# Two softmax buffers instead of three, three transposed buffers instead of two, and an earlier place for a load, in a channel attention

## The chip, the cores and the metric

The kernel runs on one core of a Trainium2 chip. The metric is the time of one execution on the device in microseconds (us); the lower, the better. The core has five engines with an instruction stream each: TensorE (PE; its weight loads are shown as PEld), VectorE (DVE), ScalarE (ACT), GpSimd (POOL) and SyncE (SP, which here issues DMAs). They run in parallel, each in its own order, and wait for one another on semaphores that count up.

## The reference, cut to what matters

The program computes four layers one after the other on x of shape (8, 256, 512): an attention over a context, a channel attention, a transformer block with two attentions and an MLP, and a recurrent block. The change touches the second layer alone. There the 512 features are the positions and the 256 tokens the channels (`z1ss` is x, `u1ss` the context); 16 heads of 64:

```python
h = einsum('od,bdl->bol', Wq_list[i], z1ss[:, :, s:e]) + einsum('od,bdl->bol', Wi_list[i], u1ss[:, :, s:e])
q, k, v = split(concatenate(chunks, axis=2), 3, axis=1)      # each (8, 16, 64, 512)
score = einsum('bndi,bndj->bnij', q + r_w_bias, k) * SCALE   # 512 x 512 for each batch and head
prob = softmax(score, axis=-1)
attn_vec = einsum('bnij,bndj->bndi', prob, v)
x = einsum('od,bdl->bol', Wo, attn_vec) + bo + z1ss
return (x - mean(x, axis=1)) * rsqrt(var(x, axis=1) + LN_EPS)
```

So for each of 8 batches and 16 heads a 512 x 512 matrix of probabilities is made, and then has to be turned, so that the position summed over lies on the partitions for the last product with v.

## The kernel before, in words

`channel_attention` works on couples of head pairs. A **batch** b in the code is one of the 8 batches for one of 4 couples, so there are 32 (BATCHES); a **unit** n is one pair of heads of it, 64 in all (UNITS), two to a batch. A unit has four **tiles** t of 128 rows of the score matrices of its two heads. For a tile these steps follow one another, each on its own engine:

- TensorE, `score` (L668): the scores of both heads into PSUM, one of two banks by turns (t % 2). It waits until the exponentials of the tile two before are done.
- VectorE, `tops` (L1047): the row maxima.
- ScalarE, `exponentials` (L863): exp into a buffer `pr` in SBUF, with the row sums; two instructions, one for each head.
- VectorE, `invert` (L1053, L1055): the reciprocal of the sums.
- ScalarE, `make_shares` (L873): pr times the reciprocal, rounded to 16 bits, into a buffer `share`; two instructions.
- VectorE, `take_rest` (L1063): what the rounding left over, also 16 bits, into the same buffer; it reads pr and share.
- SyncE, `turn` (L552): one DMA that transposes the tile's share buffer into half of a buffer `shareT`; a shareT buffer holds two tiles, half a unit. It waits for take_rest, and for the product that last read the shareT buffer.
- TensorE, `mix` (L684): half a unit of shareT times v.

Three buffers of pr and of share are used in turn (TILES = 3, `slot`), and two of shareT (TURNED = 2). The waits at L861 and L871 keep a buffer until its readers are done: the exponentials of a tile wait until take_rest of the tile three before is done, the shares until the transposition of the tile three before has landed. A transposition waits at L551 until the mixing product two halves back is done.

The order on every engine is written out by hand, unit by unit; `for n in range(-1, UNITS)` treats even and odd n apart. Pass n makes the softmax of unit n + 1 and the mixing product of unit n. In an even pass TensorE runs scores 0 and 1, the output product of the batch before (`output`, L703), score 2, mix, score 3, the queries and keys of unit n + 2, mix, and the first half of the next batch's values. In an odd pass it runs scores 0 and 1, the other half of the values, score 2, queries, score 3, mix, keys, mix. ScalarE runs, in both, the exponentials of tiles 0 and 1, shares 0, exponentials 2, shares 1, exponentials 3, shares 2, shares 3, with the rounding of queries, keys and values between; at the end it rounds the mixed product (`round_output`, o_hi, L880), from which VectorE takes the rest (`split_output`, o_lo, L1093), and in an odd pass the next inputs (`round_inputs`, L831). `output` waits for o_lo. VectorE's order is seen in L1154 to L1208.

SyncE issues, for each pass n, the four transpositions of unit n + 1, and between them, at fixed places, loads of weights and, in even passes, the next batch's z and c (`load_zu`, L543, two DMAs of 512 KB). `load_zu` first waits until GpSimd has split the rows that lie in the buffer (x_lo, L987). Its data are rounded by `round_inputs` at the end of the odd pass. SyncE issues in order: an instruction that waits holds up those behind it.

Of the kernel before, what the change touches and what calls it, by code (L numbers as in the profile page):

```python
# [409 lines left out]
def channel_attention(nc, semaphores, z, c, w_qk, w_v, w_o, bo, q_bias, out, ahead, here, following, w_after):  # L410
# [14 lines left out]
    TURNED, TILES = 2, 3  # L425
    MIX_ORDER = ((0, 2), (1, 1), (0, 1), (1, 0), (0, 0))
    with ExitStack() as ctx:
# [24 lines left out]
        pr = [sb(f"pr{u}", [P, 2, FEAT]) for u in range(TILES)]  # L452


        share = [sb(f"share{u}", [P, 2, 2, FEAT], F16) for u in range(TILES)]

        shareT = [sb(f"shareT{u}", [P, 2, 2, QT, 2, P], F16) for u in range(TURNED)]
# [52 lines left out]
        def slot(n, t):  # L510

            return (QT * n + t) % TILES
# [16 lines left out]
        def _(sp):  # L529
# [18 lines left out]
            def turn(n, t):  # L548
                sp.wait_ge(rest_by_dve, 2 * tiles(n, t))
                half = 2 * n + t // 2  # L550
                after(sp, mixed, 2 * (half - TURNED + 1))  # L551
                sp.dma_start_transpose(shareT[half % TURNED][:, :, :, :, t % 2, :].rearrange("p h a m i -> p (h a m) i"),  # L552
                                       share[slot(n, t)][:, :, :, :].rearrange("p h a j -> p (h a j)")).then_inc(turned[t], 16)
# [21 lines left out]
            for n in range(UNITS - 1):  # L575
                b = n // 2
                turn(n + 1, 0)
                turn(n + 1, 1)
# [11 lines left out]
                if n % 2 == 0 and b + 2 < BATCHES:  # L590
                    load_zu(b + 2)
# [17 lines left out]
        def _(pe):  # L609
# [63 lines left out]
            def mix(n, half):  # L673
# [5 lines left out]
                source, values_of = shareT[(2 * n + half) % TURNED], v[n // 2 % 2]  # L679
# [122 lines left out]
        def _(act):  # L802
# [54 lines left out]
            def exponentials(n, t):  # L857
# [3 lines left out]
                after(act, rest_by_dve, 2 * (tiles(n, t) - TILES))  # L861
                for h in range(2):
                    act.activation(pr[slot(n, t)][:, h, :], ps_s[:, t % 2, h, :], ACT.Exp, bias=top[:, t, h:h + 1],  # L863
                                   accum_out=mass[:, t, h:h + 1]).then_inc(exped, 1)

            def make_shares(n, t):
# [4 lines left out]
                after(act, turned[(t - TILES) % QT], 16 * ((QT * n + t - TILES) // QT + 1))  # L871
                for h in range(2):
                    act.activation(share[slot(n, t)][:, h, 0, :], pr[slot(n, t)][:, h, :], ACT.Copy, scale=inv[:, t, h:h + 1]).then_inc(share_by_act, 1)  # L873
# [155 lines left out]
        def _(dve):  # L1029
# [27 lines left out]
            def take_rest(n, t):  # L1057
# [3 lines left out]
                for h in range(2):  # L1061
                    dve.wait_ge(share_by_act, 2 * (QT * n + t) + h + 1)
                    dve.scalar_tensor_tensor(out=share[slot(n, t)][:, h, 1, :], in0=pr[slot(n, t)][:, h, :], scalar=inv[:, t, h:h + 1],  # L1063
                                             in1=share[slot(n, t)][:, h, 0, :], op0=ALU.mult, op1=ALU.subtract).then_inc(rest_by_dve, 1)
# [2529 lines left out]
```

## Time and profile before

| | |
|---|---|
| median of three runs | 3515.2 us (3514.82 to 3520.36) |
| profiled execution | 3520.36 us, span of its profile 3518.6 us |
| busy: PE, PEld, DVE, ACT, POOL | 93%, 74%, 72%, 56%, 43% of the span |
| the transpositions, L552 | 256, from 229.5 to 1439.8 us |
| loads of z and c (`ahead_piece<-x`, `<-in_c`) | 512 KB each, median 4.3 and 5.0 us to landing |
| loads of w_v (`ahead_xn`, `ahead_rows<-in_L_w_v`) | 512 KB each, median 4.9 and 5.6 us to landing |

The profile is of one execution. A busy share says how long an engine had something in hand, not whether anybody waited for it; therefore the waits matter. In a timeline each row is an instruction (or a few merged into one, then with their number) with its start, its length, its engine and line, and in brackets how long the engine was idle before it and what ended that. "To landing" is the time from the start of a DMA's issue to its data's arrival. A row of SyncE's queue (SPq) is the time that an issue took, not that of the transfer. The channel attention runs from about 200 to 1480 us of the span.

### The profile page before, as it was taken

The page shows a single profiled execution, that of the slowest core. Times are in us where ns is not written, and L with a number is a line of the kernel's source. Part 1 is how long each engine was busy: PE and PEld are TensorE (multiplying, and loading weights), DVE is VectorE, ACT ScalarE, POOL GpSimd, SP SyncE. Part 2 cuts the span into 40 slices and gives each one's busy share as a digit, 9 for nine tenths or more (in the row PEclk, how much of TensorE's full clock was granted, in tenths as well). Part 3 has the DMA queues.
Part 4 walks back from the last instruction along what each step waited for, and adds up shares of the span by engine and source line. Part 5 has one row for each costly group of instructions (what it writes and reads, how often), then busy time and mean ns, then how long its engine had stood idle before and what let it go on. Part 6 is the DMA issues. An engine that isn't in the chain of part 4 may idle for free. (4 is left out here: it accounts for less than half of the span.)

```text
span 3518.6 us, 64821 instructions
## 1 busy us (share of the span) xinstructions
PE 3266.7 (93%) x25550; PEld 2595.7 (74%) x25550; DVE 2541.7 (72%) x3255; ACT 1984.5 (56%) x4517; POOL 1518.4 (43%) x944
## 2 busy tenths in 40 slices
PE   8989999999999999789999998899988899999978
PEld 6868888888888888578877886799975555565534
DVE  2468888878888888577778777655536777787776
ACT  2147777777777777466777676555532333333312
POOL 2212222222222222046656666455545566776753
PEclk9989999999999999899999999899998999999988
DMA  3357676766776655500021111200040000000000
GB/s 127 124 159 153 144 149 144 167 150 144 151 168 145 132 134 131 174 16 32 31 77 57 43 43 52 94 25 25 19 140 10 13 19 19 1 19 19 13 18 13
DMA packets 628904, 289.81 MB, mean 82 GB/s; under 512 B 548865, under 2 KB 567297, under 8 KB 628609
## 3 DMA queue, kind: packets, MB, share of 16 engines
q1 hardware_dynamic: 626432, 281.58, 31.6%
q8 instruction: 198, 3.24, 0.4%
q10 hardware_dynamic: 2176, 4.19, 0.3%
q14 instruction: 98, 0.80, 0.1%
HBM read 126.34 MB, written 25.17 MB: 43 GB/s over the span
## 5 line engine op out<-in xcount | busy, mean ns | idle before, releaser
L1502 POOL TENSOR_TENSOR tok_pr<-tok_pr,tok_ma 128x1024 f32<-128x1024 f32 x128 | 305.8, 2414 | 266.6 <-DVE tok_pr L1887 266.6
L2867 POOL TENSOR_TENSOR rec_rs<-rec_sE,rec_rT 128x1024 f32<-128x1024 f32 x128 | 316.6, 2474 | 232.3 <-DVE rec_sE L3378 183.6
L863 ACT ACTIVATE l_pr<-l_ps_s,l_top 128x512 f32<-128x512 f32 x512 | 348.0, 691 | 100.8 <-DVE l_top L1047 99.5
L1063 DVE SCALAR_TENSOR_TENSOR l_share<-l_pr,l_inv,l_share 128x512 f16<-128x512 f32 x512 | 364.7, 754 | 15.2 <-ACT l_share L873 15.2
L873 ACT ACTIVATE l_share<-l_pr,l_inv 128x512 f16<-128x512 f32 x512 | 342.0, 721 | 54.9 <-DVE l_inv L1055 37.0
L1047 DVE TENSOR_REDUCE l_top<-l_ps_s 128x2 f32<-128x1024 f32 x256 | 306.1, 1216 | 54.6 <-PE l_ps_s L668 54.6
L684 PE MATMUL l_ps_c<-l_shareT,l_v 128*64 128x256 f16 x5120 | 306.9, 275 | 5.4 <-DVE l_o_lo L1093 5.4
L684 PEld LDWEIGHTS l_ps_c<-l_shareT,l_v 128*64 128x64 bf16 x5120 | 272.0, 110 | 39.6 <-issue 30.9
L3378 DVE TENSOR_TENSOR_SCAN rec_sE<-rec_wE,rec_ps_v 128x1024 f32<-128x1024 f32 x128 | 292.6, 2286 | 4.4
L1000 POOL CAST l_v<-l_v_rest 128x512 bf16<-128x512 f32 x64 | 39.0, 610 | 580.5 <-DVE l_v_rest L1071 580.5
L1762 ACT ACTIVATE tok_pr<-tok_pr,tok_shift 128x256 f32<-128x256 f32 x512 | 254.6, 500 | 11.6 <-DVE tok_shift L1895 10.9
L987 POOL TENSOR_TENSOR l_x_lo<-ahead_piece,l_x_hi 128x1024 fp32r<-128x1024 f32 x63 | 149.2, 2388 | 257.2 <-ACT l_x_hi L831 257.2
L1895 DVE TENSOR_REDUCE tok_shift<-tok_pr 128x4 f32<-128x1024 f32 x128 | 155.5, 1216 | 49.7 <-POOL tok_pr L1502 48.5
L3375 DVE TENSOR_TENSOR rec_ps_v<-rec_ps_v,rec_kT 128x1024 f32<-128x1024 f32 x128 | 156.4, 1222 | 37.9 <-ACT rec_kT L3229 27.7
L1887 DVE TENSOR_TENSOR tok_pr<-tok_ps_s,tok_mk 128x1024 f32<-128x1024 f32 x128 | 155.6, 1216 | 6.4 <-PE tok_ps_s L1585 6.4
L1596 PE MATMUL tok_ps_t<-tok_ident,tok_pr 128*128 128x128 f32 x1024 | 139.4, 280 | 17.5 <-DVE tok_pT L1900 11.4
L2426 DVE TENSOR_SCALAR ahead_piece<-ahead_piece 128x512 f32<-128x512 f32 x64 | 35.9, 561 | 161.7 <-ACT ahead_piece L2300 161.7
L615 PE MATMUL l_ps_a<-l_x_hi,l_w_lo 128*128 128x256 f32 x504 | 152.0, 302 | 0.0
L1596 PEld LDWEIGHTS tok_ps_t<-tok_ident,tok_pr 128*128 128x128 f32 x1024 | 114.5, 143 | 46.9 <-issue 28.6
L615 PE MATMUL l_ps_b<-l_x_hi,l_w_lo 128*128 128x256 f32 x504 | 147.1, 292 | 0.0
L2243 PE MATMUL mlp_ps_h<-mlp_ln_hi,mlp_w_hi 128*128 128x256 f32 x512 | 143.2, 280 | 0.0
L615 PE MATMUL l_ps_a<-l_x_hi,l_w_hi 128*128 128x256 f32 x504 | 143.1, 284 | 0.0
(530 smaller groups left out, 9787.3 us busy)
## 6 DMA issues: line engine op xcount, KB each, us to landing
ahead_piece<-x SPq DMA_DIRECT2D x32, 512.0 KB, 4.3
ahead_piece<-in_c SPq DMA_DIRECT2D x32, 512.0 KB, 5.0
ahead_rows<-x SPq DMA_DIRECT2D x21, 512.0 KB, 3.7
x<-tok_xb SPq DMA_DIRECT2D x16, 512.0 KB, 2.8
ahead_piece<-in_L_w_qk SPq DMA_DIRECT2D x14, 512.0 KB, 6.2
l_xt<-in_xT SPq DMA_DIRECT2D x8, 512.0 KB, 6.0
l_ct<-in_cT SPq DMA_DIRECT2D x8, 512.0 KB, 6.9
l_xn<-in_x SPq DMA_DIRECT2D x8, 512.0 KB, 4.6
```

The lines of the kernel that those rows point to most:

```text
L615: mm = pe.matmul(bank[:, where], a[w][:, part, half * SLOTS + s, :], x[:, s, where], start=(s == 0 and a is w_lo), stop=(s == SLOTS - 1 an ...
L684: mm = pe.matmul(ps_c[own(h), half * TOK:(half + 1) * TOK], values_of[piece][:, m, (n % 2) * P + h * DH:(n % 2) * P + (h + 1) * DH], sourc ...
L863: act.activation(pr[slot(n, t)][:, h, :], ps_s[:, t % 2, h, :], ACT.Exp, bias=top[:, t, h:h + 1], accum_out=mass[:, t, h:h + 1]).then_inc( ...
L873: act.activation(share[slot(n, t)][:, h, 0, :], pr[slot(n, t)][:, h, :], ACT.Copy, scale=inv[:, t, h:h + 1]).then_inc(share_by_act, 1)
L1047: dve.tensor_reduce(top[:, t, :], ps_s[:, t % 2, :, :], AXIS.X, ALU.max, negate=True).then_inc(topped, 1)
L1063: dve.scalar_tensor_tensor(out=share[slot(n, t)][:, h, 1, :], in0=pr[slot(n, t)][:, h, :], scalar=inv[:, t, h:h + 1], in1=share[slot(n, t) ...
L1502: pool.tensor_tensor(tile, tile, ma[u][:, :, :].rearrange("p t k -> p (t k)").unsqueeze(1).to_broadcast([P, 2, TT * TOK]), ALU.add).then_i ...
L1596: mm = pe.transpose(ps_t[:, i, t, m * P:(m + 1) * P], pr[n % RING][:, i, m, t * P:(t + 1) * P], ident[:, :])
L1762: ins = act.activation(tile, tile, ACT.Exp, bias=shift[n % RING][:, i, m:m + 1], accum_out=mass[n // 2 % 2][:, m, n % 2 * 2 + i:n % 2 * 2 ...
L2867: pool.tensor_tensor(rs[j % 2][:, :, :], sE[j % 2][:, :, :], rT[s][:, :, :], ALU.mult).then_inc(rs_made, 1)
L3375: dve.tensor_tensor(ps_v[j % 2][:, :, :], ps_v[j % 2][:, :, :], kT[s][:, :, 0:TOK], ALU.mult).then_inc(kv_made, 1)
L3378: dve.tensor_tensor_scan(sE[j % 2][:, :, :].rearrange("p c t -> p (c t)"), wE[s][:, :, :].rearrange("p c t -> p (c t)"), ps_v[j % 2][:, :, ...
```

## The change

TILES and TURNED go. pr and share get two buffers each, chosen by t % 2; shareT gets three (RING). One pr buffer takes 4 KB of each partition, one share buffer 4 KB, one shareT buffer 8 KB, so the memory stays the same. The exponentials now wait for take_rest of the tile two before (`most(*before(n, t))`), the shares for the landing of the tile two before, and a transposition for the mixing product three halves back. `load_zu` moves from behind the transposition of tile 3 to behind that of tile 0.

```diff
--- before.py
+++ after.py
@@ -422,7 +422,7 @@
     UNITS = 2 * BATCHES
     FINAL = BATCHES - BATCH
     EARLY = 5
-    TURNED, TILES = 2, 3
+    RING = 3
     MIX_ORDER = ((0, 2), (1, 1), (0, 1), (1, 0), (0, 0))
     with ExitStack() as ctx:
         def sb(name, shape, dtype=F32):
@@ -449,12 +449,12 @@
 
         v = [[sb(f"v{u}_{i}", [P, QT, 2 * P], BF16) for i in range(3)] for u in range(2)]
         v_rest = sb("v_rest", [P, 2, 2 * P])
-        pr = [sb(f"pr{u}", [P, 2, FEAT]) for u in range(TILES)]
-
-
-        share = [sb(f"share{u}", [P, 2, 2, FEAT], F16) for u in range(TILES)]
-
-        shareT = [sb(f"shareT{u}", [P, 2, 2, QT, 2, P], F16) for u in range(TURNED)]
+        pr = [sb(f"pr{u}", [P, 2, FEAT]) for u in range(2)]
+
+
+        share = [sb(f"share{u}", [P, 2, 2, FEAT], F16) for u in range(2)]
+
+        shareT = [sb(f"shareT{u}", [P, 2, 2, QT, 2, P], F16) for u in range(RING)]
         top, mass, inv = (sb(n, [P, QT, 2]) for n in ("top", "mass", "inv"))
         o_hi, o_lo = ([sb(f"o_{n}{u}", [P, FEAT], F32R) for u in range(2)] for n in ("hi", "lo"))
 
@@ -507,9 +507,13 @@
 
             return QT * n + t + 1
 
-        def slot(n, t):
-
-            return (QT * n + t) % TILES
+        def most(n, t):
+
+            return 2 * tiles(n, t)
+
+        def before(n, t):
+
+            return (n, t - 2) if t > 1 else (n - 1, t + 2)
 
         def own(h):
             return slice(h * DH, (h + 1) * DH)
@@ -546,11 +550,11 @@
                     sp.dma_start(zu[:, src * CT:(src + 1) * CT, :], batch_rows(a, b % BATCH)).then_inc(zu_loaded, 16)
 
             def turn(n, t):
-                sp.wait_ge(rest_by_dve, 2 * tiles(n, t))
+                sp.wait_ge(rest_by_dve, most(n, t))
                 half = 2 * n + t // 2
-                after(sp, mixed, 2 * (half - TURNED + 1))
-                sp.dma_start_transpose(shareT[half % TURNED][:, :, :, :, t % 2, :].rearrange("p h a m i -> p (h a m) i"),
-                                       share[slot(n, t)][:, :, :, :].rearrange("p h a j -> p (h a j)")).then_inc(turned[t], 16)
+                after(sp, mixed, 2 * (half - RING + 1))
+                sp.dma_start_transpose(shareT[half % RING][:, :, :, :, t % 2, :].rearrange("p h a m i -> p (h a m) i"),
+                                       share[t % 2][:, :, :, :].rearrange("p h a j -> p (h a j)")).then_inc(turned[t], 16)
 
             def store(n, signal):
                 sp.wait_ge(normed, n + 1)
@@ -575,6 +579,8 @@
             for n in range(UNITS - 1):
                 b = n // 2
                 turn(n + 1, 0)
+                if n % 2 == 0 and b + 2 < BATCHES:
+                    load_zu(b + 2)
                 turn(n + 1, 1)
                 if n % 2 == 0 and b % BATCH == 2 and b + BATCH < BATCHES:
                     load_wv(b // BATCH + 1, 0)
@@ -587,8 +593,6 @@
                     if b > BATCH:
                         load_w(2 * (b // BATCH) + 2)
                 turn(n + 1, 3)
-                if n % 2 == 0 and b + 2 < BATCHES:
-                    load_zu(b + 2)
                 if n == UNITS - 2:
                     for k in range(2):
                         store(k, (first_stored, batch1_stored)[k])
@@ -676,7 +680,7 @@
                 if half == 0:
                     pe.wait_ge(v_kept, 2 * (n // 2) + 2)
                     after(pe, o_split, n)
-                source, values_of = shareT[(2 * n + half) % TURNED], v[n // 2 % 2]
+                source, values_of = shareT[(2 * n + half) % RING], v[n // 2 % 2]
                 for m in range(QT):
                     for part, piece in MIX_ORDER:
                         for h in range(2):
@@ -858,9 +862,9 @@
                 if n >= UNITS:
                     return
                 act.wait_ge(topped, tiles(n, t))
-                after(act, rest_by_dve, 2 * (tiles(n, t) - TILES))
+                after(act, rest_by_dve, most(*before(n, t)))
                 for h in range(2):
-                    act.activation(pr[slot(n, t)][:, h, :], ps_s[:, t % 2, h, :], ACT.Exp, bias=top[:, t, h:h + 1],
+                    act.activation(pr[t % 2][:, h, :], ps_s[:, t % 2, h, :], ACT.Exp, bias=top[:, t, h:h + 1],
                                    accum_out=mass[:, t, h:h + 1]).then_inc(exped, 1)
 
             def make_shares(n, t):
@@ -868,9 +872,9 @@
                 if n >= UNITS:
                     return
                 act.wait_ge(inverted, tiles(n, t))
-                after(act, turned[(t - TILES) % QT], 16 * ((QT * n + t - TILES) // QT + 1))
+                after(act, turned[(t + 2) % QT], 16 * (n + t // 2))
                 for h in range(2):
-                    act.activation(share[slot(n, t)][:, h, 0, :], pr[slot(n, t)][:, h, :], ACT.Copy, scale=inv[:, t, h:h + 1]).then_inc(share_by_act, 1)
+                    act.activation(share[t % 2][:, h, 0, :], pr[t % 2][:, h, :], ACT.Copy, scale=inv[:, t, h:h + 1]).then_inc(share_by_act, 1)
 
             def round_output(n):
                 if n < 0:
@@ -1060,8 +1064,8 @@
                     return
                 for h in range(2):
                     dve.wait_ge(share_by_act, 2 * (QT * n + t) + h + 1)
-                    dve.scalar_tensor_tensor(out=share[slot(n, t)][:, h, 1, :], in0=pr[slot(n, t)][:, h, :], scalar=inv[:, t, h:h + 1],
-                                             in1=share[slot(n, t)][:, h, 0, :], op0=ALU.mult, op1=ALU.subtract).then_inc(rest_by_dve, 1)
+                    dve.scalar_tensor_tensor(out=share[t % 2][:, h, 1, :], in0=pr[t % 2][:, h, :], scalar=inv[:, t, h:h + 1],
+                                             in1=share[t % 2][:, h, 0, :], op0=ALU.mult, op1=ALU.subtract).then_inc(rest_by_dve, 1)
 
             def rest_values(b, half):
                 if b >= BATCHES:
```

On TensorE, VectorE, ScalarE and GpSimd the instructions stand in the same order as before. On SyncE the load moves. First SyncE before, at the end of unit 0 and in unit 1; `l1_share` and `l1_shareT` carry the number of the buffer, `ahead_piece1` is where z (`x1`) and c land:

```order
L552 DMA_TRANSPOSE l1_shareT1<-l1_share2 128x16x128
L552 DMA_TRANSPOSE l1_shareT1<-l1_share0 128x16x128
L552 DMA_TRANSPOSE l1_shareT0<-l1_share1 128x16x128
L552 DMA_TRANSPOSE l1_shareT0<-l1_share2 128x16x128
L552 DMA_TRANSPOSE l1_shareT1<-l1_share0 128x16x128
L552 DMA_TRANSPOSE l1_shareT1<-l1_share1 128x16x128
L546 DMA ahead_piece1<-x1 128x2x512
L546 DMA ahead_piece1<-in_c 128x2x512
```

And the same place of SyncE after the change:

```order
L556 DMA_TRANSPOSE l1_shareT1<-l1_share0 128x16x128
L556 DMA_TRANSPOSE l1_shareT1<-l1_share1 128x16x128
L556 DMA_TRANSPOSE l1_shareT2<-l1_share0 128x16x128
L550 DMA ahead_piece1<-x1 128x2x512
L550 DMA ahead_piece1<-in_c 128x2x512
L556 DMA_TRANSPOSE l1_shareT2<-l1_share1 128x16x128
L556 DMA_TRANSPOSE l1_shareT0<-l1_share0 128x16x128
L556 DMA_TRANSPOSE l1_shareT0<-l1_share1 128x16x128
```

The two loads now stand between the transpositions of tiles 0 and 1 of the unit, share buffers come round after two tiles instead of three, and a shareT buffer after three halves instead of two.

ScalarE before, the softmax of one unit in an even pass (`l1_pr` is written by the exponentials, `l1_share` by the shares):

```order
L863 ACTIVATE l1_pr2,l1_mass<-l1_ps_s,l1_top 128x512 x2
L863 ACTIVATE l1_pr0,l1_mass<-l1_ps_s,l1_top 128x512 x2
L873 ACTIVATE l1_share2<-l1_pr2,l1_inv 128x512 x2
L863 ACTIVATE l1_pr1,l1_mass<-l1_ps_s,l1_top 128x512 x2
L873 ACTIVATE l1_share0<-l1_pr0,l1_inv 128x512 x2
L863 ACTIVATE l1_pr2,l1_mass<-l1_ps_s,l1_top 128x512 x2
L841 ACTIVATE l1_q_hi0<-l1_ps_a,l1_qb 128x512
L873 ACTIVATE l1_share1<-l1_pr1,l1_inv 128x512 x2
L847 ACTIVATE l1_k_hi0<-l1_ps_b 128x512
```

And ScalarE after, at the same place:

```order
L867 ACTIVATE l1_pr0,l1_mass<-l1_ps_s,l1_top 128x512 x2
L867 ACTIVATE l1_pr1,l1_mass<-l1_ps_s,l1_top 128x512 x2
L877 ACTIVATE l1_share0<-l1_pr0,l1_inv 128x512 x2
L867 ACTIVATE l1_pr0,l1_mass<-l1_ps_s,l1_top 128x512 x2
L877 ACTIVATE l1_share1<-l1_pr1,l1_inv 128x512 x2
L867 ACTIVATE l1_pr1,l1_mass<-l1_ps_s,l1_top 128x512 x2
L845 ACTIVATE l1_q_hi0<-l1_ps_a,l1_qb 128x512
L877 ACTIVATE l1_share0<-l1_pr0,l1_inv 128x512 x2
L851 ACTIVATE l1_k_hi0<-l1_ps_b 128x512
```

Nothing moved in this order. The buffers differ: the exponentials of tile 2, the fourth row, now write the pr buffer of tile 0 instead of a third one.

## Rows read from the trace of the kernel before

**Rows 1.** Windows, 400:1200; PE, PEld, DVE, ACT, POOL busy; clock; DMA share; GB/s

```profile
400.00:1200.00 800.00, 787.31 (x7711) 680.97 (x7712) 670.96 (x1080) 609.08 (x1254) 191.19 (x133) 1.00 0.69 150
```

**Rows 2.** Waits of PE and PEld, 400:1200: total us, times, longest

```profile
PE l_ps_a L703 <- DVE l_o_lo L1093: 7.4, 8, 2.4
...
PEld l_ps_a L703 <- DVE l_o_lo L1093: 16.0, 21, 2.8
```

**Rows 3.** Waits of SyncE's queue, 400 to 1200

```profile
SPq L504 <- PE l_ps_c L684: 338.4, 83, 10.1
```

**Rows 4.** Timeline of ScalarE, even pass: start, us; idle time in brackets

```profile
699.53 0.69 ACT L863 ACTIVATE l_pr<-l_ps_s,l_top 128x512 f32<-128x512 f32 x1 [0.39 <-DVE l_top L1047]
...
700.88 1.33 ACT L873 ACTIVATE l_share<-l_pr,l_inv 128x512 f16<-128x512 f32 x2
...
706.34 1.33 ACT L873 ACTIVATE l_share<-l_pr,l_inv 128x512 f16<-128x512 f32 x2
...
711.19 0.60 ACT L854 ACTIVATE l_v<-l_ps_d 128x512 bf16<-128x512 f32 x1 [2.41 <-PE l_ps_d L654]
...
713.68 0.69 ACT L863 ACTIVATE l_pr<-l_ps_s,l_top 128x512 f32<-128x512 f32 x1 [1.89 <-DVE l_top L1047]
...
750.71 0.69 ACT L863 ACTIVATE l_pr<-l_ps_s,l_top 128x512 f32<-128x512 f32 x1 [1.89 <-DVE l_top L1047]
```

**Rows 5.** Timeline of VectorE, odd pass

```profile
718.15 1.39 DVE L1063 SCALAR_TENSOR_TENSOR l_share<-l_pr,l_inv,l_share 128x512 f16<-128x512 f32 x2
...
722.74 1.40 DVE L1063 SCALAR_TENSOR_TENSOR l_share<-l_pr,l_inv,l_share 128x512 f16<-128x512 f32 x2
...
728.97 0.69 DVE L1093 SCALAR_TENSOR_TENSOR l_o_lo<-l_ps_c,l_o_hi 128x512 fp32r<-128x512 f32 x1
```

**Rows 6.** Timeline of TensorE, odd pass

```profile
715.71 0.50 PE L668 MATMUL l_ps_s<-l_k_hi,l_q_lo 64*128 64x512 f32 x2
...
729.79 0.50 PE L703 MATMUL l_ps_a<-l_o_hi,l_wo_lo 128*128 128x512 f32 x1
```

**Rows 7.** Timeline of ScalarE, odd pass

```profile
718.06 0.71 ACT L863 ACTIVATE l_pr<-l_ps_s,l_top 128x512 f32<-128x512 f32 x1
...
720.34 1.33 ACT L873 ACTIVATE l_share<-l_pr,l_inv 128x512 f16<-128x512 f32 x2
...
726.88 1.34 ACT L873 ACTIVATE l_share<-l_pr,l_inv 128x512 f16<-128x512 f32 x2 [0.28 <-DMA l_shareT<-l_share]
```

**Rows 8.** Timeline of VectorE, even pass

```profile
699.68 1.39 DVE L1063 SCALAR_TENSOR_TENSOR l_share<-l_pr,l_inv,l_share 128x512 f16<-128x512 f32 x2
...
707.09 1.41 DVE L1063 SCALAR_TENSOR_TENSOR l_share<-l_pr,l_inv,l_share 128x512 f16<-128x512 f32 x2
...
711.82 0.69 DVE L1071 TENSOR_TENSOR l_v_rest<-l_ps_d,l_v 128x512 f32<-128x512 f32 x1 [2.31 <-ACT l_v L854]
```

**Rows 9.** Landings (400:1200; of 634.04; of 935.18) and SyncE's timeline there

```profile
DMA to landing us min/median/max: 3.6/3.9/9.8
...
631.36 0.60 SPq L537 DMA_DIRECT2D ahead_xn<-in_L_w_v  x1
...
634.04 3.05 SPq L552 DMA_TRANSPOSE l_shareT<-l_share  x1
...
DMA to landing us min/median/max: 5.1/5.1/5.1
...
933.87 0.57 SPq L537 DMA_DIRECT2D ahead_xn<-in_L_w_v  x1
...
935.18 5.22 SPq L552 DMA_TRANSPOSE l_shareT<-l_share  x1
...
DMA to landing us min/median/max: 8.1/8.1/8.1
```

**Rows 10.** Timelines of GpSimd and SyncE, even pass

```profile
692.81 4.74 POOL L987 TENSOR_TENSOR l_x_lo<-ahead_piece,l_x_hi 128x1024 fp32r<-128x1024 f32 x2 [7.90 <-ACT l_x_hi L831]
...
701.10 1.76 SPq L552 DMA_TRANSPOSE l_shareT<-l_share  x1
```


## The prediction

> **What bounds the kernel now.** I read the busy times by stretch first: in 400 to 1200 us, deep in the channel attention, TensorE is busy 787.3 of 800 us at a granted clock of 1.00 [rows 1]. So this stage is TensorE's, only some 13 us in 800 are left to win, and what makes TensorE wait longer is paid in full. The waits say where it waits: at L703, the output product, for VectorE's o_lo (L1093), 7.4 us with TensorE idle, 16.0 us counted at the weight load [rows 2]. SyncE's queue waits far longer, 338.4 us for the mixing product to release a shareT buffer [rows 3], but that is a queue, and costs time only where somebody waits for a transposition.
>
> I then followed one batch, two units, from about 694 to 731, and looked at others to see that they repeat. A batch takes 37.0 us: the first exponentials of an odd pass stand at 713.68, those of the next at 750.71 [rows 4]. It has two halves. In the even pass (unit n even; its softmax is that of n+1) ScalarE has room: it sits idle 2.41 us at 711.19 until the values product is done [rows 4]. In the odd pass it has none: o_lo starts at 728.97 and takes 0.69 [rows 5], and TensorE's output starts at 729.79 [rows 6], 0.13 us after o_lo's end. A delay of the even pass has a cover; one of the odd pass reaches TensorE at once.
>
> **The change, part by part.** Nothing is added to or removed from TensorE, VectorE, ScalarE or GpSimd, and 256 transpositions stay 256. What changes are three waits and a place in SyncE's queue.
>
> *The third shareT.* A transposition now waits for the mixing product three halves back. Today that product holds back the first transposition of the odd pass, and the last pair of shares starts at 726.88 after 0.28 us of waiting for its landing [rows 7]. Taking that away gives ScalarE at most those 0.28 us there.
>
> *The exponentials wait for the rest two tiles back instead of three.* Tile 2 overwrites the pr that take_rest of tile 0 reads.
> Odd pass: rest 0 runs from 718.15 for 1.39, to 719.54 [rows 5]; exp 2 was at 718.06 [rows 7] and goes to 719.6, +1.5. The shares of tile 1 came 2.28 after exp 2, at 720.34 [rows 7], now about 721.9. A rest ends about 2.16 after its shares start (706.34 to 707.09 + 1.41) [rows 4, 8], so rest 1 could end at 724.0; VectorE, in its own order, reached it at 722.74 and ended it at 724.14 [rows 5] anyway. So rest 1 does not move. Exp 3 must now follow it: 724.15; then, at 1.35 for exponentials or shares (699.53 to 700.88) [rows 4], shares 2 at 725.5, k_hi at 726.9 (its keys product is over by then, as today k_hi stands ahead of 726.88), shares 3 free to start at 727.4, against 726.88.
>
> *The shares wait for the landing two tiles back.* Shares 3 overwrite the buffer of tile 1, so they wait for rest 1 (724.14) plus a landing. Undisturbed that takes 3.9 us, the median of 170, the least 3.6 [rows 9]: 728.05. That is later than 727.4, so it ends last: +1.2 us on 726.88 (0.9 with a landing of 3.6; 1.6 if a hand-over of 0.4, as the idle time before 699.53, comes on top [rows 4]). Rest 3, o_hi and o_lo hang on these shares, TensorE on o_lo. **Term A: 1.2 us for each of 31 odd passes, 37 us.** Behind the waiting shares ScalarE also holds the rounding of the next inputs and the next exponentials; they move by the same 1.2, and so does the even pass.
>
> *The even pass, before the load is counted.* Rest 0 ends at 699.68 + 1.39 = 701.07 [rows 8]; exp 2 goes from 699.53 to 701.1, shares 1 from 700.88 to 702.45 [rows 4], rest 1 ends at 702.45 + 2.16 = 704.6, and with 3.9 its transposition would land at 708.5. Shares 3 would then start at 708.5 instead of 706.34 [rows 4]. From their start it is 2.16 to the end of rest 3, 0.7 for o_lo [rows 5], and 1.86 from v_rest at 711.82 to exp 0 at 713.68 [rows 4, 8]: exp 0 at 713.2, earlier than today's 713.68, which hangs on TensorE. The 2.41 us of idle time hides it: cost nothing.
>
> *The load of the next z and c goes ahead of tile 1's transposition.* It moves past three transpositions. Its own wait, for GpSimd's x_lo, is met at 692.81 + 4.74 = 697.55, before tile 0's transposition is issued at 701.10 [rows 10], so it does not hold SyncE by waiting; and nobody waits for the load today. But it puts two DMAs of 512 KB on the DMA engines at about 702.9 (701.10 + 1.76 [rows 10]), 1.7 us before tile 1's transposition. That has happened in this trace with other loads of the same size. A transposition issued 1.3 us after the first of two loads (935.18 against 933.87) landed after 8.1 us; one issued 2.7 us after (634.04 against 631.36) after 5.1 [rows 9]. Ours lies between; I take the middle, 6.6, so a landing at 711.2 (709.7 to 712.7 by the ends). Shares 3 start then, exp 0 at 711.2 + 4.72 = 715.9, its two halves are done 1.35 later, at 717.3, and only then may TensorE start the score product of tile 2, which it started at 715.71 [rows 6]. **Term B: 1.6 us (0.1 to 3.1) for each of 30 batches that load, 48 us.** The odd chain starts from there, so B adds to A.
>
> A rule speaks for a smaller B. The Trainium skill (DMA: Bandwidth & Descriptors, "Where 436 GB/s comes from") puts the limit from HBM to one core at about 358 GB/s. By it the two loads take an estimated 2.9 us, our transposition would wait 1.2 and land 5.1 after its issue, B would be 0.1 and the sum about that of A alone. The trace does not agree: by the same reckoning the transposition at 935.18 would have landed after 5.5, and took 8.1 [rows 9].
>
> **Sum.** 37 + 48 = 85 us. The profiled execution took 3520.4 us (span 3518.6), which gives 3605; the median of the three runs is 3515.2, 5 us lower, and on it I forecast 3600 us.
>
> **Rivals.**
> - *The load is hidden (A alone).* If tile 1's transposition lands by 709.7, after 5.1 as the one at 634.04 [rows 9], the even pass stays under its cover and 37 us remain: 3552. For it: the load is only a megabyte, and 1.7 us ahead. Against: 8.1 us at a distance of 1.3.
> - *Both waits are covered (the change does not bite).* Two buffers would be as good as three, if the landing came within 2.7 us of rest 1 in the odd pass (726.88 less 724.14 [rows 5, 7]); 3515. Against it stands that no landing of 170 was under 3.6 [rows 9].
>  The Trainium skill advises two buffers to overlap a DMA with compute (Trainium Kernel Development and Optimization, Best Practices); by that two would do, but the row's 3.6 speaks against it here.
> - *Faster.* The transpositions no longer wait for the mixing product (338.4 us of SyncE's queue [rows 3]); if shares 3 of the odd pass then started earlier than today, o_lo would too, and TensorE would win back what it waits there: 7.4 us per 21 batches, 11 us over 31, up to 35 by the weight load's 16.0 + 7.4 [rows 2]; some 3500. It decides if rest 1 ended by about 722.9 (726.88 less 3.9), but VectorE begins it at 722.74 [rows 5].
> - *SyncE's queue clogs.* Behind the load the issue itself lasted 5.22 us at 935.18 [rows 9] instead of 1.76; the transpositions of tiles 2 and 3 stand behind it, and the next unit's shares 0 and 1 now wait for these. Then each batch pays both upper ends, 1.6 and 3.1: 50 + 93 = 143 us, 3658. It decides if transpositions behind the load land after 8 us or more.
>
> **How the numbers follow.** Forecast case 0.57, load hidden 0.23, clogged queue 0.12, nothing 0.05, faster 0.03. The bounds of the terms run from 3515 + 28 (A at 0.9, B at 0) to 3658; with a little left out at each end the range is 3540 to 3645. A change of under 0.2% (7 us) cannot be told from none with this kernel. Slower by more: the first three cases, 0.92; same 0.05; faster 0.03.
>
> **What would show it right or wrong.** Right: in the profile after, ScalarE's exponentials of tile 2 wait for VectorE's rest in every unit; the shares' wait for the transposition grows from a few tenths to one or several us per unit; a batch takes about 39.8 us instead of 37.0; TensorE's wait for o_lo rises by about 1.2 us a batch, and a new wait for the exponentials stands before the odd pass's score product of tile 2, about 1.6 us; SyncE's wait for the mixing product is gone; transpositions issued after the load land after 5 to 8 us. The other stages do not move. Wrong: if those late landings are there but TensorE does not wait at that score product, B is mis-sized; if o_lo is not later against TensorE, A falls. A forecast off by more than the range would mean a wait that I have not seen, most likely in SyncE's queue, or that the clock falls when TensorE pauses; at today's pauses of up to 2.8 us [rows 2] it is 1.00 [rows 1].

## The result and the profile after

The changed kernel takes 3636.2 us, the median of four runs (3626.89 to 3648.37), beside 3515.5 of the kernel before (four runs, 3514.82 to 3520.36). The ratio of the times is 1.0342, with a 95% interval of 1.0306 to 1.0379: 121 us more. The profiled execution after took 3641.64 us with a span of 3639.8 (before 3518.6), so the two profiles differ by the same 121 us.

All of it arises in the channel attention. This row of a line's summary gives the issues of the transpositions: count, nanoseconds of one (least, median, most), first and last start in us. First before, then after:

```profile
L552 SPq DMA_TRANSPOSE l_shareT<-l_share x256: 1315/1658/8066, 229.5 to 1439.8; - x128
```

```profile
L556 SPq DMA_TRANSPOSE l_shareT<-l_share x256: 1317/1630/8239, 228.2 to 1564.8; - x128
```

The first transposition stands within 1.3 us of where it stood, the last is 125.0 us later, 4 us more than the whole program. The stages behind it moved, but lost nothing.

In the window that [rows 1] shows of before, TensorE had 787.31 us of work; now it has this (columns as there):

```profile
400.00:1200.00 800.00, 730.41 (x6870) 631.99 (x6867) 589.58 (x957) 531.92 (x1110) 165.67 (x116) 0.96 0.64 134
```

6870 products instead of 7711 in the same 800 us, and the granted clock is no longer 1.00 but 0.96. The waits of TensorE and ScalarE in that window (total us, times, longest) say where the rest went:

```profile
ACT l_pr L867 <- DVE l_share L1067: 117.4, 74, 2.6
...
ACT l_share L877 <- DMA l_shareT<-l_share: 80.5, 38, 4.9
...
PE l_ps_s L672 <- ACT l_pr L867: 46.2, 19, 4.4
...
PE l_ps_a L707 <- DVE l_o_lo L1097: 17.3, 19, 2.6
```

The last row answers to the 7.4 of [rows 2]. The one above it is new and the larger: once a batch the score product waits for the exponentials, 2.4 us on the mean. On ScalarE the exponentials wait for the rest 74 times, twice a pass (tiles 2 and 3), a wait that is not in the list of before, and the shares wait for a landing once a pass, each time at tile 3, 80.5 us in all. That last kind was, in the waits of the kernel before,

```profile
ACT l_share L873 <- DMA l_shareT<-l_share: 14.1, 21, 2.2
```

SyncE's wait for the mixing product [rows 3] is gone from the list; its queue now waits for VectorE's rest alone.

One batch shows the new chain in order of time. SyncE in the even pass, and the landing of the transposition at 758.71:

```profile
757.14 0.57 SPq L550 DMA_DIRECT2D ahead_piece<-x  x1
757.76 0.46 SPq L550 DMA_DIRECT2D ahead_piece<-in_c  x1
758.71 4.64 SPq L556 DMA_TRANSPOSE l_shareT<-l_share  x1
```

```profile
DMA to landing us min/median/max: 8.2/8.2/8.2
```

ScalarE in the same stretch:

```profile
755.17 0.69 ACT L867 ACTIVATE l_pr<-l_ps_s,l_top 128x512 f32<-128x512 f32 x1 [2.04 <-DVE l_share L1067]
...
767.00 1.34 ACT L877 ACTIVATE l_share<-l_pr,l_inv 128x512 f16<-128x512 f32 x2 [4.49 <-DMA l_shareT<-l_share]
...
771.53 0.69 ACT L867 ACTIVATE l_pr<-l_ps_s,l_top 128x512 f32<-128x512 f32 x1 [2.23 <-DVE l_top L1051]
```

and TensorE behind it:

```profile
773.03 0.79 PE L672 MATMUL l_ps_s<-l_k_hi,l_q_lo 64*128 64x512 f32 x2 [3.25 <-ACT l_pr L867]
...
779.46 0.50 PE L672 MATMUL l_ps_s<-l_k_hi,l_q_lo 64*128 64x512 f32 x2
```

Tile 1's transposition, issued 1.57 us behind the first load, lands at 758.71 + 8.2 = 766.9; the shares of tile 3 start at 767.00; the next pass's first exponentials at 771.53; and TensorE, out of work at 769.8, gets its score product of tile 2 at 773.03. Its next score product stands at 779.46, 6.43 us later. Before, that distance was 3.93, and the reason for the difference is in the granted clock (third column from the end) of the stretches at the pause, behind it and later:

```profile
768.00:772.00 4.00, 1.78 (x16) 1.57 (x14) 4.00 (x6) 1.77 (x4) 1.49 (x2) 0.99 0.50 113
772.00:778.00 6.00, 4.97 (x22) 4.22 (x23) 4.17 (x9) 4.37 (x12) 0.28 (x1) 0.50 0.06 12
778.00:784.00 6.00, 6.00 (x67) 5.26 (x67) 3.58 (x7) 3.01 (x7) 1.77 (x2) 0.94 0.40 90
```

After the pause the granted clock is 0.50 for some six us, the lower of the two levels, and the first score product lasts 0.79 us instead of 0.50. The Trainium skill (TensorE: Matmul & The Clock Gate, Part 1) tells of these two levels, 1.2 GHz after idling and 2.4 GHz under work; the trace agrees, with 0.50 and 1.00.

To compare kernels I cut each batch at three points of TensorE's timeline: the output product, the odd pass's score product of tile 2 (S2), and that of tile 3 (S3). Means in us over the batches wholly in 400 to 1200 us (e1 to e8 are the experiments below):

| | batches | period | output to S2 | S2 to S3 | S3 to output | idle before S2 | idle before output |
|---|---|---|---|---|---|---|---|
| before | 20 | 37.73 | 23.15 | 3.93 | 10.64 | 0.19 | 0.37 |
| after | 18 | 42.32 | 25.46 | 5.33 | 11.53 | 2.44 | 0.92 |
| e1 | 19 | 39.11 | 23.36 | 4.01 | 11.75 | 0.31 | 0.80 |
| e2 | 20 | 37.76 | 23.15 | 3.93 | 10.67 | 0.19 | 0.41 |
| e3 | 19 | 41.34 | 25.23 | 3.94 | 12.17 | 0.14 | 1.39 |
| e4 | 20 | 38.35 | 23.18 | 3.93 | 11.23 | 0.22 | 0.42 |
| e5 | 19 | 39.46 | 23.38 | 4.01 | 12.07 | 0.33 | 0.94 |
| e6 | 20 | 39.66 | 23.93 | 4.09 | 11.64 | 0.72 | 0.91 |
| e7 | 19 | 40.75 | 25.15 | 4.02 | 11.58 | 0.92 | 0.81 |
| e8 | 19 | 40.22 | 23.31 | 3.93 | 12.97 | 0.04 | 0.41 |

After against before, a batch is 4.59 us longer: 2.31 before S2 (the late landing), 1.40 from S2 to S3 (the clock), 0.89 from S3 to the output (the last shares of the odd pass). The clock's part is uneven: 14 of the 18 batches have an S2 to S3 of 5.37 to 6.56, four have 3.93 to 3.97. The four are those with the shortest pauses before S2, 1.04 to 1.24 us; the 14 had 1.92 to 4.39. The length alone does not decide it: behind a pause of 1.94 us in e5 the stretch took 3.93. In 1200 to 1440 us the granted clock is 0.99, as in the kernel before. The time also differs from run to run: the five runs, the profiled one included, took 3626.9, 3629.8, 3641.6, 3642.6 and 3648.4 us at mean granted clocks of 0.968, 0.967, 0.963, 0.965 and 0.963.

### The profile page after: what moved, and what is told of

Same layout as the page of the kernel before. It is cut to its first block and busy times, and to the rows that moved or that the text cites. A ratio compares the mean times of both kernels' runs of the same rounds, so it can differ in the third digit from the quotient of the medians.

```text
span 3639.8 us, 64821 instructions
## 1 busy us (share of the span) xinstructions
PE 3296.4 (91%) x25550; PEld 2621.8 (72%) x25550; DVE 2530.1 (70%) x3255; ACT 1972.3 (54%) x4517; POOL 1516.9 (42%) x944
## 5 line engine op out<-in xcount | busy, mean ns | idle before, releaser
L672 PE MATMUL l_ps_s<-l_k_hi,l_q_lo 64*128 64x512 f32 x512 | 125.8, 483 | 90.1 <-ACT l_pr L867 73.3
L1057 DVE TENSOR_TENSOR l_inv<-l_mass,l_inverse_unit 128x2 f32<-128x2 f32 x256 | 96.1, 375 | 120.5 <-ACT l_pr L867 120.5
L619 PE MATMUL l_ps_a<-l_x_hi,l_w_lo 128*128 128x256 f32 x504 | 163.4, 324 | 0.0
L619 PE MATMUL l_ps_a<-l_x_lo,l_w_hi 128*128 128x256 f32 x504 | 153.3, 304 | 0.0
L619 PE MATMUL l_ps_a<-l_x_hi,l_w_hi 128*128 128x256 f32 x504 | 152.6, 303 | 0.0
```

Of the source, the lines that this page charges most:

```text
L619: mm = pe.matmul(bank[:, where], a[w][:, part, half * SLOTS + s, :], x[:, s, where], start=(s == 0 and a is w_lo), stop=(s == SLOTS - 1 an ...
```

## The experiments

The theory was that the sum of the prediction holds with one term more: the late last shares of the odd pass (A), the late transposition behind the load (B), and a lower clock after the pause that B makes. The rivals were that the load harms by itself, and that the shorter rings alone cost it all. For e1 to e4 the kernel before stood at 3514.94 us in the same job, for e5 to e8 at 3516.99. The experiments on the kernel before have a count of their own for each ring: TURNED for shareT, PRS for pr, SHARES for share.

**e1: the rings alone.** The buffers of the changed kernel, the load in its old place.

```diff
-    TURNED, TILES = 2, 3
+    TURNED, PRS, SHARES = 3, 2, 2
```

> The changed buffers (two of pr, two of share, three of shareT), with the load of z and c left in its old place behind the transposition of tile 3. My theory: term B is the load's, so it goes whole; the even pass's shares 3 wait for an undisturbed landing of 3.6 to 3.9 us and stay under the cover, TensorE does not pause at the odd pass's score product of tile 2, and its clock stays at 1.00. Left is term A, 1.2 us for each of 31 odd passes: about 3552 us (3540 to 3565), TensorE's wait for o_lo up by some 1 us a batch. Rival (the two-tile waits themselves are the price, the load only shows it): within 20 us of the changed kernel's 3636.

Measured: 3559.43 us (3555.19 to 3562.6), ratio 1.0126 (1.0109 to 1.0143). The window and the waits in 400 to 1200 us:

```profile
400.00:1200.00 800.00, 765.42 (x7471) 662.82 (x7470) 646.31 (x1040) 580.15 (x1206) 184.61 (x129) 1.00 0.65 145
```

```profile
ACT l_share L873 <- DMA l_shareT<-l_share: 20.4, 24, 2.5
...
PE l_ps_a L703 <- DVE l_o_lo L1093: 15.9, 20, 3.1
```

The clock is back at 1.00, the wait at the score product has nearly gone, and the wait for o_lo stays. The rival, within 20 us of 3636, falls. A is thus 44.5 us, or 1.44 for each of 31 passes. Since the changed kernel differs from e1 only in the place of the load, that place costs the other 77 us (3636.2 less 3559.4).

**e2: the load alone.** The kernel before, with the load where the change puts it.

```diff
                 turn(n + 1, 0)
+                if n % 2 == 0 and b + 2 < BATCHES:
+                    load_zu(b + 2)
                 turn(n + 1, 1)
...
                 turn(n + 1, 3)
-                if n % 2 == 0 and b + 2 < BATCHES:
-                    load_zu(b + 2)
```

> The kernel before with one edit: the load of z and c stands behind the transposition of tile 0. My theory: the transposition of tile 1 lands late here too (6.5 to 8.5 us after its issue), but with three share buffers the shares of tile 3 wait for tile 0's, which is ahead of the load, and the next unit's shares 0 have time; so no change, 3515 us, within 0.2% (7 us). Rival (a load among the transpositions costs by itself, by blocking SyncE's queue): slower by 20 us or more.

Measured: 3515.11 us, ratio 1.0002 (0.9992 to 1.0011): no change. The window of 400 to 1200 us is that of before but for 0.7 us of TensorE; behind it ScalarE's wait for a landing:

```profile
400.00:1200.00 800.00, 786.64 (x7704) 680.27 (x7705) 670.81 (x1079) 607.10 (x1251) 191.24 (x133) 1.00 0.73 151
```

```profile
ACT l_share L873 <- DMA l_shareT<-l_share: 15.3, 22, 2.3
```

Yet the transposition behind the load lands late here too, after 8.0 us on the mean of the 30, later than in the changed kernel. With the three-deep rings hardly anybody waits for it: the shares' wait is 15.3 us against 14.1. The late landing is real and here free; it costs where the shares wait for the landing two tiles back.

**e4: two pr buffers alone.** The kernel before with PRS = 2 and the other counts as they were.

```diff
-    TURNED, TILES = 2, 3
+    TURNED, PRS, SHARES = 2, 2, 3
```

> The kernel before with pr buffers two instead of three, and nothing else (three share buffers, two of shareT, the load in its old place): the exponentials' wait alone. My theory: in the odd pass exponentials 2 and 3 are held up by the rests two tiles back, shares 3 can start at about 727.4 instead of 726.88 in the batch that the prediction follows, +0.5 us for each of 31 odd passes: 3531 us (3520 to 3540). Rival (the landing is what counts, the exponentials' wait is hidden): 3515, within 0.2%.

Measured: 3535.31 us (3530.71 to 3538.38), ratio 1.0062 (1.0045 to 1.008). ScalarE's waits in 400 to 1200 us:

```profile
ACT l_pr L863 <- DVE l_share L1063: 114.3, 81, 2.0
...
ACT l_share L873 <- DMA l_shareT<-l_share: 2.6, 3, 1.5
```

The exponentials wait for the rest twice a pass (tiles 2 and 3) nearly everywhere, the shares for hardly any landing. The period grows by 0.62, nearly all of it between S3 and the output. So 20 of A's 44 us come from pr. The Trainium skill (Trainium Kernel Development and Optimization, Best Practices) advises two buffers to overlap a DMA with compute; here two pr buffers alone cost 20 us, with no DMA in their reuse, and the changed rings together 44.

**e8: two share buffers alone.** The kernel before with three pr, two share and two shareT.

```diff
-    TURNED, TILES = 2, 3
+    TURNED, PRS, SHARES = 2, 3, 2
```

> The kernel before with share buffers two instead of three, and nothing else (three of pr, two of shareT, the load in its old place): the shares' wait for the landing two tiles back, without the third shareT. My theory: a transposition still waits for the mixing product two halves back, so in the odd pass tile 0's and 1's are issued at 723.0 and 724.4 in the batch that the prediction follows, tile 1's lands at 728.7, and shares 3 start there instead of at 726.88: +1.9 us for each of 31 odd passes, 3574 us (3560 to 3590). Against the changed buffers with the load in its old place (3559) that says what the third shareT buys. Rival (the third shareT buys nothing): within 8 us of 3559.

Measured: 3596.5 us (3595.41 to 3597.01), ratio 1.0224 (1.0207 to 1.0241). This missed: 22 us over the middle of what was expected, 6.5 over its upper end. The ordinary batches, those that take 37.02 to 37.14 us before, came out as expected: 13 of the 14 take 38.84 to 39.02, where 1.9 us more was expected. But the theory had counted every batch as such a one, and those in which ScalarE also rounds new weights (L811) and their neighbours took 2.5 to 5.1 us more than before in 400 to 1200 us. One of them, in the timelines: SyncE's queue, with the landing of the transposition of 511.24 behind it, then ScalarE, then TensorE.

```profile
500.84 0.49 SPq L546 DMA_DIRECT2D ahead_piece<-in_c  x1
511.24 4.75 SPq L552 DMA_TRANSPOSE l_shareT<-l_share  x2
```

```profile
DMA to landing us min/median/max: 5.4/5.4/5.4
```

```profile
516.77 1.33 ACT L873 ACTIVATE l_share<-l_pr,l_inv 128x512 f16<-128x512 f32 x2 [4.61 <-DMA l_shareT<-l_share]
```

```profile
521.01 0.80 PE L668 MATMUL l_ps_s<-l_k_hi,l_q_lo 64*128 64x512 f32 x2 [4.53 <-issue]
```

The transposition of tile 0 is not issued before the mixing product has given its shareT free, a wait of 9.8 us; it lands at 516.64, and until then the shares of tile 2, which need tile 0's buffer, stand 4.61 us on ScalarE with the rounding of weights and keys behind them. TensorE pauses 4.53, and its clock falls here too:

```profile
519.00:526.00 7.00, 4.99 (x17) 3.71 (x18) 6.10 (x7) 6.13 (x13) 3.74 (x2) 0.51 0.89 220
```

How much of the 22 us is the clock's was not separated. With three shareT buffers (e1, which has two pr buffers besides) the whole is at 3559. So the third shareT, which looked worth 0.3 us a pass in the kernel before, is worth about 37 us (35 against the kernel before of each job) as soon as share has only two: it pays for the change's own damage.

**e3: TensorE kept busy before S2, eight products.** The changed kernel, and before the odd pass's score product of tile 2 eight products of 128x128 into a bank that is free there, whose result nobody reads.

```diff
+                        if n > 0:
+                            pe.wait_ge(v_rested, 2 * b + 1)
+                            for _ in range(8):
+                                pe.matmul(ps_d[:, 0:P], mean_of[:, :], mean_of[:, :], start=True, stop=True)
                     score(n + 1, 2)
```

> The changed kernel with eight extra 128x128 products of a constant matrix on TensorE, into a bank that nobody reads, right before the score product of tile 2 in odd passes, where TensorE pauses 2.2 to 3.3 us in the changed kernel. My theory: part of the changed kernel's time is TensorE running at half its granted clock for some us after that pause (0.96 granted over 400 to 1200 us instead of 1.00); the products fill the pause, the clock stays up, and 1.2 to 1.7 us a batch come back: about 3590 us (3580 to 3605). Rival (the pauses alone are the price, ScalarE and VectorE set the pace and a slower TensorE is hidden behind them): no gain, 3630 to 3650.

Measured: 3624.38 us (3621.57 to 3629.0), ratio 1.0319 (1.0302 to 1.0336), an interval that overlaps with that of the changed kernel. This missed, and so did its rival. The clock did what was expected, 1.00 in 400 to 1200 us and an S2 to S3 of 3.94. But the products were too many, as the timelines of ScalarE and of TensorE show:

```profile
714.70 0.68 ACT L867 ACTIVATE l_pr<-l_ps_s,l_top 128x512 f32<-128x512 f32 x1
```

```profile
715.14 1.95 PE L788 MATMUL l_ps_d<-l_mean_of 128*128 128x128 f32 x16
717.02 0.50 PE L668 MATMUL l_ps_s<-l_k_hi,l_q_lo 64*128 64x512 f32 x2
```

The second exponential of tile 0 is over at 715.38, and the score product that waited for it starts only at 717.02, behind the 1.95 us of added products. VectorE takes the maxima of that tile 2 ahead of the rest of tile 0, for which the exponentials of tile 2 wait, so these came late as well:

```profile
720.95 0.69 ACT L867 ACTIVATE l_pr<-l_ps_s,l_top 128x512 f32<-128x512 f32 x1 [2.44 <-DVE l_share L1067]
```

The products thus held up the softmax itself; in the table the loss stands behind S3 (12.17 us to the output, 11.58 in e7 below).

**e7: the same with four products.** To halve that.

```diff
-                            for _ in range(8):
+                            for _ in range(4):
```

> The changed kernel with four extra 128x128 products on TensorE before the odd pass's score product of tile 2 (a pause of about 2.4 us in the changed kernel, of which they take 1 us), where the earlier run had eight and these sometimes held up the score product themselves. My theory: the stretch from that score product to the next is 5.3 us a batch in the changed kernel because TensorE runs at half its clock after the pause, 3.9 with the clock up; about 1 us a batch of it reaches the end: 3636 - 25 = 3611 us (3600 to 3622), granted clock 1.00. Rival (the slow stretch is hidden): 3630 to 3645. If four products do not keep the clock up, no change either, and the granted clock tells that apart.

Measured: 3616.4 us (3615.2 to 3619.03), ratio 1.0283 (1.0265 to 1.03), within what was expected and below the interval of the changed kernel. The window and ScalarE's wait for a landing in 400 to 1200 us, and the issues of the transpositions:

```profile
400.00:1200.00 800.00, 754.07 (x7317) 652.53 (x7316) 612.56 (x993) 554.69 (x1157) 177.07 (x122) 1.00 0.66 141
```

```profile
ACT l_share L877 <- DMA l_shareT<-l_share: 75.4, 38, 4.9
```

```profile
L552 SPq DMA_TRANSPOSE l_shareT<-l_share x256: 1317/1624/8648, 226.9 to 1538.2; - x128
```

The shares wait as long as in the changed kernel, 75.4 against 80.5 us, so the delay itself is untouched; the clock is at 1.00 on the mean of the window, and S2 to S3 at 4.02. Useless work on the engine that bounds the stage makes the program 20 us faster. In the profiled executions the last transposition is issued 26.6 us earlier (1538.2 for 1564.8). The cuts say the same: over the 30 batches from 283 us on, S2 to S3 adds up to 31.0 us above 3.93 each in the changed kernel and to 4.8 in e7, 26.2 us less, while output to S2 adds up to 766.0 and 766.8, no gain. It is the clock's stretch alone that became shorter.

**e5: the load one transposition later.** The rings of the change, the load behind tile 1's transposition instead of ahead of it.

```diff
                 turn(n + 1, 0)
-                if n % 2 == 0 and b + 2 < BATCHES:
-                    load_zu(b + 2)
                 turn(n + 1, 1)
+                if n % 2 == 0 and b + 2 < BATCHES:
+                    load_zu(b + 2)
```

> The changed kernel with the load of z and c moved by one place, behind the transposition of tile 1 instead of before it. My theory: what term B costs is not the load among the transpositions but that it lies ahead of the one that the shares of tile 3 wait for. Now it lies ahead of tile 2's, for which the next unit's shares 0 wait; these come some 11 us after that transposition is issued, and a landing of 5.5 to 7 us is done by then. So the time is that of the kernel with the load in its old place, 3559 us (3550 to 3570), no pause at the odd pass's score product, clock 1.00. Rival (any load between the transpositions clogs SyncE's queue): 3590 or more.

Measured: 3570.93 us (3568.55 to 3573.2), ratio 1.0154 (1.0137 to 1.0171); 1 us outside of what was expected of the theory, far from the rival's. The window and ScalarE's wait for a landing in 400 to 1200 us:

```profile
400.00:1200.00 800.00, 758.83 (x7393) 656.56 (x7393) 640.60 (x1030) 576.13 (x1199) 184.40 (x128) 1.00 0.67 144
```

```profile
ACT l_share L873 <- DMA l_shareT<-l_share: 32.1, 32, 2.7
```

One place in SyncE's queue, between one transposition and the next, is worth 65 us of the 77. The same bytes, one transposition later, cost 12 us over e1, whose source was not followed up; what costs the rest is that they lie ahead of the one transposition whose landing is on the chain.

**e6: half of the load.** The rings of the change, z in the new place and c in the old one.

```diff
                 turn(n + 1, 0)
+                if n % 2 == 0 and b + 2 < BATCHES:
+                    load_zu(b + 2, (0,))
                 turn(n + 1, 1)
...
                 turn(n + 1, 3)
                 if n % 2 == 0 and b + 2 < BATCHES:
-                    load_zu(b + 2)
+                    load_zu(b + 2, (1,))
```

> The changed kernel with half of the load (z) in the new place, behind the transposition of tile 0, and the other half (c) in the old one. My theory: what the load costs is its length on the DMA engines: two DMAs made the transposition behind them land 6.9 us after its issue on the mean, against 3.7 undisturbed; one should make it about 5.3, which is 0.3 us beyond what the even pass hides; no pause long enough to slow TensorE's clock: 3559 + 30 x 0.3 = 3568 us (3555 to 3585). Rival (the place in the queue counts, not the length): 3620 or more.

Measured: 3573.87 us (3571.23 to 3577.61), ratio 1.0158 (1.0141 to 1.0175), as expected. The waits of ScalarE and TensorE in 400 to 1200 us:

```profile
ACT l_share L875 <- DMA l_shareT<-l_share: 43.5, 37, 3.0
...
PE l_ps_s L670 <- ACT l_pr L865: 14.2, 12, 2.1
```

With 512 KB ahead of the transposition the delay is mostly covered: 14.4 us over e1, where a megabyte costs 77, the clock's 27 among them. That fits a cover being used up, not a price for each byte: the half costs a fifth.

No version beat the kernel before. Three buffers of everything would need 8 KB more of each partition than either kernel uses; it was not tried.

## Why the prediction was right, and where it was off

The direction, the two terms and the chains behind them were as forecast; the size was not. 3636.2 lies in the range, but nearer to the clogged queue's 3658 than to the forecast's 3600: a third term is in it that the sum did not have. It helps to place the last transposition of the profiled executions of before, e1, e7 and after, at 1439.8, 1484.6, 1538.2 and 1564.8 us; here is the row of e1:

```profile
L552 SPq DMA_TRANSPOSE l_shareT<-l_share x256: 1317/1623/8338, 227.2 to 1484.6; - x128
```

From before to e1 is A, 44.8 us; from e1 to e7 the late landing, 53.6; from e7 to after the clock, 26.6. Together 125.0, of which the end of the program shows 121. The two terms of the sum are thus 98 us for the forecast's 85. (e7 separates the last two only about: a batch of its 19 still has an S2 to S3 of 5.43.)

- **Term A: forecast 1.2 us for a pass, measured 1.44.** The mechanism held: exponentials wait for the rest, the shares of tile 3 for a landing, 0.5 to 0.9 us in 16 of 19 odd passes of the changed kernel (the sum had 728.05 less 727.4, 0.65), and TensorE for o_lo, though that wait rose by 0.55 us a batch (0.92 for 0.37) and not by 1.2. For the batch that the prediction followed the sum was even a little large: in e4 the 14 ordinary batches take 0.5 us more than before (37.54 to 37.73 for 37.02 to 37.14), which is the 727.4 less 726.88 of [rows 7], and in e1 most take 1.0 more (eight of them 37.97 to 38.07). What was small is the count of every pass as an ordinary one: batches in which new weights are loaded or rounded cost more, in e1 41.72 for 38.60 us before or 40.61 for 37.14. That the two errors partly cancel in the 44 us is luck.
- **Term B: forecast 1.6 us for a batch and 48 in all, measured 1.8 and 54, without the clock.** The landing behind the load was taken as 6.6 us, between the two of [rows 9]; it was 6.9 on the mean of 30 (5.4 to 8.6). By the prediction's own steps that is 1.9. The rest of the chain fits to a few tenths: from shares 3 to the next pass's exponentials 4.53 us for 4.72, from there to the score product 1.50 for 1.35.
- **The clock: forecast to stay at 1.00, cost 0; measured about 20 us (e7 against after), 27 between the two profiles.** This is the step that failed. The prediction saw the pause of TensorE coming, in its place (1.6 us, measured 2.4), and charged only its length. It leant on today's pauses of up to 2.8 us at a clock of 1.00 [rows 1, 2]. But that 1.00 is a mean over 800 us, and the longest pause of TensorE in it was in fact followed by a fall; in the kernel before, the output product at 1183.36 and the window from 1183 us on read

```profile
1183.36 0.80 PE L703 MATMUL l_ps_a<-l_o_hi,l_wo_lo 128*128 128x512 f32 x1 [2.38 <-DVE l_o_lo L1093]
```

```profile
1183.00:1187.00 4.00, 3.64 (x9) 2.89 (x10) 3.24 (x5) 3.70 (x9) 3.70 (x2) 0.57 0.58 131
```

The first product takes 0.80 us there, where [rows 6] has 0.50, and the granted clock is 0.57 over four us: the trace at hand spoke against the step. The prediction named a fall of the clock only as a reason for a miss beyond the range.
- **The even pass is covered without the load: right but for 0.2 us.** In e1 the idle time before S2 is 0.31 us for 0.19, and output to S2 takes 23.36 for 23.15.
- **The third shareT gains at most 0.28 us in the odd pass: not run by itself in the kernel before, and not the whole of its worth.** e8 shows about 37 us beside two share buffers.
- **The rival that the load is hidden, 3552:** it fell. By the Trainium skill's limit of 358 GB/s (DMA: Bandwidth & Descriptors, "Where 436 GB/s comes from") B would have been 0.1 us a batch; a landing after 6.9 us and 54 us between e1 and e7 speak against it, and the measurement decides.
- **The rival that SyncE's queue clogs, 3658:** near in time, but its mechanism is not there. In the changed kernel the shares waited 38 times for a landing in 400 to 1200 us, once a pass and each time at tile 3; a wait at shares 0 and 1 of the next unit, which the rival needs, would have been a second one in a pass. Landings of 8 us or more, from which it was to decide, were 4 of 30. The time came near it by the clock.
- **Both waits covered, or faster:** fell. SyncE's 338.4 us of waiting for the mixing product [rows 3] went away and gave TensorE nothing.

## What to carry to other kernels

The depth of a ring is the latency that it can hide: to shorten one, follow the reuse of its slot through every step until it is free again, the landing of a DMA included, and to lengthen another helps only where somebody waited for it. A load can cost nearly 2% by standing one place earlier in a queue, if the transfer behind it is on the chain (e5), and nothing where that transfer has slack (e2). And where a change makes the engine that bounds the stage pause, ask what its clock does afterwards, and look for the answer in a window of a few us behind the longest pause of the trace at hand: a mean over the stage hides it. Last, before a cost of one batch is multiplied by the number of batches, look at how many of them are like it.

## What the runs showed of the hardware

- A pause of TensorE of 3.25 us was followed by some 6 us at a granted clock of 0.50, in which S2 to S3 took 6.43 us instead of 3.93. Of the 18 batches of the changed kernel in 400 to 1200 us, the 14 with a pause of 1.92 to 4.39 us before S2 took 5.37 to 6.56, the four with 1.04 to 1.24 us 3.93 to 3.97. In the kernel before, a pause of 2.38 us was followed by 0.57 over four us. Four products of 128x128 put into the pause kept the mean clock at 1.00 over the window and took 20 us off the program, though nobody uses their results.
- A transposition of SBUF to SBUF issued 1.2 to 2.5 us behind the first of two loads of 512 KB landed after 5.4 to 8.6 us in the changed kernel, after 8.0 on the mean in e2, and the median of all in 400 to 1200 us is 3.9 before [rows 9]. Its issue held SyncE for 4.64 us at 758.71, beside 1.63 in the median.
